# Row-maximum search at one product per key tile, and concept sums with the probabilities stationary

### What does this kernel compute?

```python
# x: (8, 512, 64, 64) float32, n = 4096 pixels, latent 64, 256 concepts; conv1x1 scales w by 1/sqrt(fan-in)
th, ph, g = conv1x1(x, w_theta), conv1x1(x, w_phi), conv1x1(x, w_g)       # (8, 64, 4096)
lat = softmax_rows(th^T ph) @ g^T          # 4096 x 4096 scores a batch, never stored
lat = lat.reshape(B, 64, 64, 64)           # memory order kept, axes reinterpreted
sa_out = gamma_sa * conv1x1(lat, w_o) + x
enc = conv1x1(sa_out, w_theta)
lat2 = softmax_rows(enc^T concepts^T) @ concepts
lat2 = lat2.reshape(B, 64, 64, 64)
out = gamma_moca * conv1x1(lat2, w_o) + sa_out
```

### What does the change do?

Of the search, each tile now has one product: in blocks 1 to 6, tiles 0 to 25 take entries 6 to 31 of the next block, and tiles 26 to 31 take entries 0 to 5 of the block after it. Block 0 still lays all 32 of block 1 over 26 tiles and adds six of block 2; block 6 has only 26 and block 7 none. `tile_max` has two halves for that, the bank of an entry goes by the parity of block and entry, and the shift row lies in bank j % 2 and is made in tile 26, not 27. The load of a block's search queries is issued at the head of the block, takes only the 64 high rows, and in the projection waits for those rows alone, which ScalarE now writes first. In the concept attention the two sum products with the values stationary (65 rows out, 512 columns), ScalarE's copy and the four transposes are replaced by eight products with the probabilities stationary and 65 columns, which leave their result in `side_bank[1]` as the normalization wants it; some waits on `clat_ready` are added because that bank is now held until then. In the projection TensorE's wait on `lat_ready` moves from the first product of g to the first use of `side_bank[1]`.

```diff
-SHIFT_STEP = 27
-SEARCHED = [min(SEARCHES, -(-(t + 1) * SEARCHES // 26)) for t in range(KEYTILES)]
+
+
+NEXT = 26
+HURRIED = [-(-t * SEARCHES // NEXT) for t in range(NEXT + 1)]
+
+
+def searches(j, t):
+
+    if t >= NEXT:
+        return [(j + 2, t - NEXT)] if j + 2 < BLOCKS else []
+    if j == 0:
+        return [(1, i) for i in range(HURRIED[t], HURRIED[t + 1])]
+    return [(j + 1, t + KEYTILES - NEXT)] if j + 1 < BLOCKS else []
...
-        tile_max = sb("tile_max", [PART, SUBS, BLOCKS])
+        tile_max = sb("tile_max", [PART, 2, SUBS, BLOCKS])
...
             def load_search_q(b, j, parity):
-                sp.dma_start(raw(search_q[:, parity, :]), raw(queries_flat[:, q_cols(b, j)]))\
+                sp.dma_start(raw(search_q[0:64, parity, :]), raw(queries_flat[0:64, q_cols(b, j)]))\
                   .then_inc(search_q_loaded[parity], 16)
...
                     if j < 2:
-                        sp.wait_ge(low_ready, b * BLOCKS + j + 1 + FIRST)
+                        sp.wait_ge(queries_high, b * BLOCKS + j + 1)
                         load_search_q(b, j, j)
...
             def attend(b, j, side):
+                if j < BLOCKS - 2:
+                    load_next(b, j)
                 if j == 0:
                     load_side_lat(b, j, side)
                 if side >= 2:
@@ -349,8 +364,6 @@
                 load_side_mix(b, j, side)
                 if j > 0:
                     store_lat(b, j - 1)
-                if j < BLOCKS - 2:
-                    load_next(b, j)
                 if j < BLOCKS - 1:
                     load_side_lat(b, j + 1, side)
                 if side >= 1:
...
                 act.wait_ge(thetaphi_ready, kb + 1)
+                nc.scalar.activation(queries_flat[0:64, q_cols(b, j)], tp[0:64, :], ACT.Copy)\
+                    .then_inc(queries_high, 1)
                 nc.scalar.activation(keys_high[0:64, block_cols(j)], tp[64:128, :], ACT.Copy)
                 nc.scalar.activation(keys_high[64:128, block_cols(j)], tp[64:128, :], ACT.Copy)
-                nc.scalar.activation(queries_flat[0:64, q_cols(b, j)], tp[0:64, :], ACT.Copy)
                 nc.scalar.activation(queries_shift[0:64, block_cols(j)], tp[0:64, :], ACT.Copy)\
                     .then_inc(high_ready, 1)
...
-                nc.scalar.activation(queries_shift[64:65, block_cols(j)], max_bank[0][0:1, :], ACT.Copy)\
+                nc.scalar.activation(queries_shift[64:65, block_cols(j)], max_bank[j % 2][0:1, :], ACT.Copy)\
...
-                    if t == SHIFT_STEP + LEAD - 1 and not last:
+                    if t == NEXT + LEAD - 1 and not last:
...
+            nc.vector.memset(raw(search_q[64:128, :, :]), 0.0)
...
-                    turned = banks[0][:, 0:SUBS * (LATENT + 1)].rearrange("p (s c) -> p s c", s=SUBS)
-                    dve.wait_ge(csums_turned, n1 + 1)
+                    turned = banks[1][:, 0:SUBS * (LATENT + 1)].rearrange("p (s c) -> p s c", s=SUBS)
+                    dve.wait_ge(csums_ready, n1 + 1)
...
-                done = 0
                 for t in range(KEYTILES):
                     add_probs(b, j, t)
-                    if not last:
-                        for i in range(done, SEARCHED[t]):
-                            take_max((n + 1) * SEARCHES + i, tile_max[:, i % SUBS, i // SUBS:i // SUBS + 1],
-                                     max_bank[i % 2])
-                        if done < SEARCHES == SEARCHED[t]:
-                            finish_max(n + 1)
-                        done = SEARCHED[t]
+                    for to, i in searches(j, t):
+                        take_max((b * BLOCKS + to) * SEARCHES + i, tile_max[:, to % 2, i % SUBS, i // SUBS:i // SUBS + 1],
+                                 max_bank[(to + i) % 2])
+                        if i == SEARCHES - 1:
+                            finish_max(b * BLOCKS + to)
...
-            def search(kb, parity, i):
-
+            def search(b, j, i):
+
+                kb = b * BLOCKS + j
                 entry = kb * SEARCHES + i
-                pe.wait_ge(max_taken, entry - 1 + SEARCH_BANKS)
-                mm(max_bank[i % 2][:, :], search_q[:, parity, (i % SUBS) * PART:(i % SUBS + 1) * PART],
+                if i == 0:
+                    pe.wait_ge(search_q_loaded[j % 2], 16 * (b * (BLOCKS // 2) + j // 2 + 1))
+                    pe.wait_ge(max_taken, entry + SEARCH_BANKS)
+                elif i == 1:
+                    pe.wait_ge(shift_taken, kb)
+                else:
+                    pe.wait_ge(max_taken, entry - 1 + SEARCH_BANKS)
+                mm(max_bank[(j + i) % 2][:, :], search_q[:, j % 2, (i % SUBS) * PART:(i % SUBS + 1) * PART],
                    keys_high[:, (i // SUBS) * BLOCK:(i // SUBS + 1) * BLOCK], start=True, stop=True)\
                     .then_inc(max_ready, 1)
...
-                    last = mm(max_bank[0][0:1, s * PART:(s + 1) * PART], row_max[:, s:s + 1], neg_ident[:, :],
+                    last = mm(max_bank[kb % 2][0:1, s * PART:(s + 1) * PART], row_max[:, s:s + 1], neg_ident[:, :],
...
+                if isinstance(j, int) and j == 0:
+                    pe.wait_ge(lat_ready, b * BLOCKS + FIRST)
...
                 if step in ("sums 0", "sums 1"):
+
+
                     t = int(step[-1])
                     pe.wait_ge(cprobs_ready, CTILES * (n1 + 1))
-                    mm(banks[1][0:LATENT + 1, :], cvalues[:, t, :], lane.cprobs[:, t, :],
-                       start=t == 0, stop=t == CTILES - 1).then_inc(csums_ready, 1)
-                if step == "turn":
-                    pe.wait_ge(csums_copied, n1 + 1)
                     for s in range(SUBS):
-                        last = nc.tensor.transpose(banks[0][:, s * (LATENT + 1):(s + 1) * (LATENT + 1)],
-                                                   lane.csums_t[:, s * PART:(s + 1) * PART],
-                                                   ident[0:LATENT + 1, 0:LATENT + 1])
-                    last.then_inc(csums_turned, 1)
+                        last = mm(banks[1][:, s * (LATENT + 1):(s + 1) * (LATENT + 1)],
+                                  lane.cprobs[:, t, s * PART:(s + 1) * PART], cvalues[:, t, :],
+                                  start=t == 0 and s == 0, stop=t == CTILES - 1, skip_group_check=True)
+                    if t == CTILES - 1:
+                        last.then_inc(csums_ready, 1)
...
-                    if not last:
-                        if t == 0:
-                            pe.wait_ge(search_q_loaded[1 - parity], 16 * (b * (BLOCKS // 2) + (j + 1) // 2 + 1))
-                        if done < SEARCHED[t]:
-                            search(kb + 1, 1 - parity, done)
-                        if t == SHIFT_STEP:
-                            shift_row(kb + 1)
+                    beside = searches(j, t)
+                    for to, i in beside[:1]:
+                        search(b, to, i)
                     ahead = t + LEAD
                     if ahead < KEYTILES or not last:
                         if ahead == KEYTILES:
@@ -1011,20 +1021,22 @@
                             score(b, j, ahead)
                         else:
                             score(b, j + 1, ahead - KEYTILES)
+                    if t == NEXT and not last:
+                        shift_row(kb + 1)
                     if t == 0:
                         pe.wait_ge(sums_copied, kb + FIRST)
                     pe.wait_ge(probs_high_ready, n + 1)
                     mm(sum_bank[:, :], values[:, t, :], probs_high[:, t % NE, :], start=t == 0, stop=False)
-                    if not last:
-                        for i in range(done + 1, SEARCHED[t]):
-                            search(kb + 1, 1 - parity, i)
-                        done = SEARCHED[t]
+                    for to, i in beside[1:]:
+                        search(b, to, i)
...
+                        elif side == 1 and PE_TURN[t] == 0:
+                            pe.wait_ge(clat_ready, kb - BLOCKS + FIRST)
...
-                        if PE_OUTPUT[t] == 1:
+                        if PE_OUTPUT[t] == 0:
                             pe.wait_ge(clat_ready, kb - BLOCKS + 1 + FIRST)
...
+                elif b == 1:
+                    pe.wait_ge(clat_ready, BLOCKS + FIRST)
...
-PE_CONCEPT = {8: "enc", 12: "max", 15: "shift", 18: "scores 0", 19: "scores 1", 21: "sums 0", 22: "sums 1",
-              25: "turn"}
-ACT_CONCEPT = {11: "enc", 18: "shift", 22: "probs", 25: "sums"}
-DVE_CONCEPT = {10: "enc", 13: "max", 25: "normalize"}
+PE_CONCEPT = {8: "enc", 12: "max", 15: "shift", 18: "scores 0", 19: "scores 1", 21: "sums 0", 22: "sums 1"}
+ACT_CONCEPT = {11: "enc", 18: "shift", 22: "probs"}
+DVE_CONCEPT = {10: "enc", 13: "max", 24: "normalize"}
```

More of the change, by code:

```diff
@@ L34, with __init__ @@
 class Lane:
-    def __init__(self, name, sem, lat_split, cqueries, cqueries_shift, crow_max, cprobs, csums_t, cinv,
+    def __init__(self, name, sem, lat_split, cqueries, cqueries_shift, crow_max, cprobs, cinv,
                  parts, mix_split, resid):
```

(23 more changed lines are left out.)

### Where does the old version spend its time?

How to read it: one execution, slowest core, us unless ns; L and a number is a source line. 1 busy time by engine, 2 the same in 40 slices (tenths; PEclk the granted TensorE clock), 3 DMA queues, 4 the chain that set the end, 5 groups by cost and what they waited for, 6 DMA issues and landing times.

```text
span 3823.2 us, 51772 instructions
## 1 busy us (share of the span) xinstructions
PE 3534.7 (92%) x15304; PEld 2593.3 (68%) x15304; DVE 3175.5 (83%) x5295; ACT 2790.2 (73%) x5185; POOL 2869.2 (75%) x2244
## 2 busy tenths in 40 slices
PE   6999999999999989999899999999999998999963
PEld 5666666666677767776677767777767776777632
DVE  6999688995899869997799968999689986999742
ACT  5777777876777868777677777877777786787720
POOL 2989768885788848888488876888678884888800
PEclk9999999999999999999999999999999999999976
DMA  4000120002222241222322222222422223122266
GB/s 129 6 12 15 45 67 23 23 20 81 77 72 72 67 124 46 68 72 77 119 72 72 70 87 86 66 70 69 123 76 72 72 67 102 50 67 70 80 217 225
DMA packets 267978, 289.63 MB, mean 76 GB/s; under 512 B 144048, under 2 KB 144560, under 8 KB 267696
## 3 DMA queue, kind: packets, MB, share of 16 engines
q1 hardware_dynamic: 267696, 286.31, 24.7%
HBM read 168.82 MB, written 100.66 MB: 70 GB/s over the span
## 4 chain that ended last, share of the span: by engine, by line
PE 47%; DVE 26%; issue 14%; POOL 5%; ACT 4%; DMA 3%; SPq 1%; ACTq 0%; POOLq 0%; DVEq 0%
DVE total_bank L725 14%; PE score_bank L904 6%; PE sum_bank L1023 6%; PE score_bank L906 6%; PE sum_bank L1017 6%; DVE tile_max L673 5%; POOL probs_low L435 5%; PE max_bank L839 5%; PE score_bank L869 4%; PE side_bank L869 3%; PE side_bank L958 3%; DVE total_bank L719 3%; DVE crow_max L748 2%; ACT probs_high L535 1%; ACT probs L532 1%
## 5 line engine op out<-in xcount | busy, mean ns | idle before, releaser
L435 POOL TENSOR_TENSOR probs_low<-probs,probs_high 128x512 fp32r<-128x512 f32 x2048 | 2628.2, 1308 | 374.7 <-PE sum_bank L1023 260.0
L532 ACT ACTIVATE probs<-score_bank 128x512 f32<-128x512 f32 x2048 | 1234.9, 603 | 528.8 <-PE score_bank L906 373.4
L673 DVE TENSOR_REDUCE tile_max<-max_bank 128x1 f32<-128x512 f32 x1920 | 1291.9, 683 | 200.5 <-PE max_bank L839 173.7
L725 DVE TENSOR_TENSOR total_bank<-total_bank,probs 128x512 f32<-128x512 f32 x1856 | 1281.5, 690 | 75.8 <-ACT probs L532 49.8
L535 ACT ACTIVATE probs_high<-score_bank 128x512 fp32r<-128x512 f32 x2048 | 1232.6, 602 | 0.0
L1023 PE MATMUL sum_bank<-probs_low,values 128*128 128x512 f32 x2048 | 852.4, 416 | 27.8 <-POOL probs_low L435 18.3
L904 PE MATMUL score_bank<-queries,keys_high 128*128 128x512 f32 x2048 | 844.2, 412 | 18.5 <-ACT probs_high L535 6.4
L839 PE MATMUL max_bank<-keys_high,search_q 128*128 128x512 f32 x1792 | 791.7, 442 | 55.5 <-DVE tile_max L673 54.6
L1017 PE MATMUL sum_bank<-probs_high,values 128*128 128x512 f32 x2048 | 816.4, 399 | 1.9 <-ACT sums_t L507 1.8
L906 PE MATMUL score_bank<-queries_shift,keys_low 128*128 128x512 f32 x2048 | 813.7, 397 | 0.0
L1023 PEld LDWEIGHTS sum_bank<-probs_low,values 128*128 128x128 f32 x2048 | 384.5, 188 | 253.0 <-POOL probs_low L435 184.0
(11 more groups left out here) (158 smaller groups left out, 3326.4 us busy)
## 6 DMA issues: line engine op xcount, KB each, us to landing
x_in<-in_x SPq DMA_DIRECT2D x64, 1024.0 KB, 5.7
resid<-in_x SPq DMA_DIRECT2D x56, 1024.0 KB, 5.7
out<-resid SPq DMA_DIRECT2D x56, 1024.0 KB, 4.9
search_q<-queries SPq DMA_DIRECT2D x64, 256.0 KB, 2.7
lat_scratch<-parts SPq DMA_DIRECT2D x128, 128.0 KB, 2.6
side_split<-lat_scratch SPq DMA_DIRECT2D x120, 128.0 KB, 3.0
mix_scratch<-parts SPq DMA_DIRECT2D x120, 128.0 KB, 2.7
side_split<-mix_scratch SPq DMA_DIRECT2D x96, 128.0 KB, 3.0
```

Of the source, the lines that this page charges most:

```text
L435: nc.gpsimd.tensor_tensor(probs_low[:, t % NL, :], probs[:, t % NE, :], raw(probs_high[:, t % NE, :]), ALU.subtract).then_inc(probs_low_re ...
L532: nc.scalar.activation(probs[:, t % NE, :], score_bank[t % 2][:, :], ACT.Exp).then_inc(probs_ready, 1)
L673: nc.vector.reduce_max(out, searched[:, :], AX.X).then_inc(max_taken, 1)
L725: nc.vector.tensor_tensor(total[:, :] if t == KEYTILES - 1 else total_bank[:, :], total_bank[:, :], probs[:, t % NE, :], ALU.add).then_inc ...
```

### How fast was the old version?

| | before |
|---|---|
| timed runs, median (lowest to highest) | 3832.22 us (3829.38 to 3833.48) |
| profiled execution | 3824.95 us, span 3823.2 us |
| PE busy | 3534.7 us (92%), 15304 instructions |
| DVE busy | 3175.5 us (83%), 5295 instructions |
| POOL busy | 2869.2 us (75%), 2244 instructions |
| ACT busy | 2790.2 us (73%), 5185 instructions |
| granted TensorE clock, mean | 0.971 |
| chain that ended last | PE 47%, DVE 26%, issue 14%, POOL 5%, ACT 4%, DMA 3% |

### What did the forecast say?

The prediction took VectorE and TensorE to share the limit in blocks 0 to 6. Some 11 us a batch, 65 us for batches 2 to 7, 10 for batches 0 and 1, and the load made about 77 us: 3755 us, range 3695 to 3805.

### Faster or slower?

The edit saved 2.3% of the run time.

The changed kernel took 3742.19 us, the median of four runs (3738.35 to 3748.22), against 3830.8 us for the kernel before in the same comparison (3824.89 to 3833.48). The ratio is 0.9772, with a 95% interval of 0.9754 to 0.979: 2.3% faster, 88.6 us. The prediction was 3755 us in a range of 3695 to 3805.

The account below looks back on a forecast made before the run.

Parts of the forecast that it names:

- What bounds the kernel: Blocks 0 to 6 of a steady batch: VectorE and TensorE share the limit, some 45 us of work each; VectorE overbooked for 26 tiles.
- A block of 46.8 us: Blocks 1 to 5 of a steady batch: search laid evenly cuts each from 49.1 to about 46.8 us, 11.5 us together.
- the even laying: Attention blocks: one search product a tile; net with block 0 and shift row 65 us in batches 2 to 7, 10 in 0 and 1.
- the earlier shift row: Attention blocks: made one tile nearer to the last maximum, it gives back about 1 us in some blocks, say 3 us a batch.
- The concept sums about even: Concept attention: long products exchanged for short ones with many weight loads, about even on TensorE; the copy was off the path.
- The early load of the search queries: Projections: loading the search queries earlier saves perhaps 0.5 us a batch.
- The way to the other side: New waits stall TensorE over 3 us in every block; with longer block 0, about 3850 us; chance of slower by over 0.2%: 0.07.
- Blocks 0 and 6: Steady batch: block 0 loses 1.5 to 2 us by six more searches; block 6, with 26, takes about 45 us, gaining 4.

### Why the time came out near the forecast, and which steps were wrong

The kernel became 88.6 us faster, 3742.19 us from 3830.8, and the forecast was 3755. The main cause is two gains, of which the forecast had named one. The search laid at one product a tile evens out the load of VectorE, so that a block goes nearly at TensorE's pace: with the search alone put back into 26 tiles the kernel took 3804.96 us, 62.8 us slower. And TensorE waits less for the search queries in the projections, and runs less at the lower clock there: with that load put back the kernel took 3779.21 us, 37.0 us slower. A third part of the change, the new place of the concept normalization, took back some 23 to 32 us.

That the total came near is luck. The attention was expected to give 75 us and gave 40.0; the projections were expected to give about 4 us and gave 42.8. There is also a slip in the sum. Its own terms for a steady batch (11.5 us for five even blocks, 4 for block 6, 3 for the shift row, less 1.5 to 2 for block 0) add up to about 17 us, and it went on with 11. With 17 the total would have been some 114 us and the time some 3718.

- **What bounds the kernel.** The forecast was that VectorE and TensorE share the limit in blocks 0 to 6, and that VectorE is overbooked for 26 tiles. This held. With the search put back into 26 tiles, all else as changed, a block took 49.34 us in place of 48.05. With it laid evenly TensorE's share of the chain that ended last is 68%, where it was 47%. The forecast's 49.1 us for a block was read from windows that were not cut at the same instruction; so cut it is 48.77, and the last block 42.87 and not about 42.

- **A block of 46.8 us, some 75 us in all from the even laying.** The size failed, by a term left out of the sum. A block takes 48.05 us, 0.72 us less than before where 2.3 was forecast, and the attention as a whole got 40.0 us shorter. The forecast listed later waits only as the way to a slower kernel, and counted the earlier shift row as a gain of 1 us in some blocks. In fact TensorE loses 1.17 us in tile 26 of blocks 0 to 5, in each batch from 1 on: its first product of the next set (the 32 search products for one block) goes to the bank whose last maximum VectorE reduces late, behind 1.03 us of concept normalization. With the normalization alone moved back behind that maximum, the kernel took 3712.21 us, a block 47.34 us, and the attention was 72.1 us shorter than before (3024.0 to 2951.9). That is near the 75, but by other parts: batches 2 to 7 give 50 us of it where 65 were forecast, and the first two 22 us where 10 were. The remaining 0.5 us of a block over 46.8 is not separated. A gain of the earlier shift row does not show: with the search in 26 tiles and all else as changed, a block took 0.57 us more than before.

- **The concept sums about even.** For the products this held: with the old sums and the normalization in its old place the attention takes 2952.1 us, with the new sums and the same place 2951.9. But the swap as it was made cost time, since the result was ready earlier and the normalization was moved up with it. With the old form and its places put back the kernel took 3715.63 us, 26.6 us faster than as changed.

- **The early load of the search queries worth 0.5 us a batch.** This step failed by about ten times. The projections got 42.8 us shorter, 5.3 us a batch. With the load put back to its old time and size, and ScalarE's copies in their old order, the kernel took 3779.21 us, 37.0 us slower, 4.6 us for each of eight batches. The forecast never looked at the trace there. The kernel before has gaps of 2.73 to 3.32 us on TensorE at the first search product of a batch, 25.9 us in all, which became 6.8 us. In six of the eight batches the granted clock fell after the gap, as in the one between batches 4 and 5: 0.76 and 0.81 of full over two stretches of 4 us, so part of the time at 1.2 GHz in place of 2.4, and four products took 1.82 us in place of 1.09. From that search product to the next projection's first product it was 6.28 us before (2279.67 to 2285.95) and is 4.72 us (2221.36 to 2226.08): there the clock adds 1.6 us to the 2.2 us of wait. That the clock falls after idling is also how the Trainium skill has it ("TensorE: Matmul & The Clock Gate", section "Part 1: The HAM clock gate"): two levels, 1.2 and 2.4 GHz, by how busy the engine has been. The trace agrees on the levels and, in most batches, on the fall: with the load late, one stretch of 4 us stood at 0.50 throughout, but after a gap of 3.29 us in the kernel before the clock stayed at 1.00.

- **The moved wait on the last block's result.** The forecast had no term for it. With the wait put back the kernel took 3752.44 us, 10.2 us slower by the medians and 16 us by the ratios, with intervals that overlap. Its gap was 0.73 us, seven times, 5 us in all. But the wait for the search queries got 5.9 us shorter in turn, so most of the loss is time at the lower clock, some 67 us in the projections where it was 51. Its size is not settled: between kernels with the same code the projections differ by up to 7.8 us.

- **The way to the other side.** The forecast named waits around the end of a set that would stall TensorE for over 3 us a block. Such a stall exists and is 1.17 us. It stands one product earlier than named, at the first search product of the next set and not the second, and the normalization is in it by standing ahead of the last maximum. A stall of 3 us in 56 blocks would be 168 us, which on top of 3755 is some 3920 us and not the 3850 of the forecast. When only the bank was changed, so that the next set's first product found a free one, the kernel took 3721.78 us, and 0.61 us of the wait moved to the shift row, which needs the same late maximum. The Trainium skill has the advice that bears on this in "Perfetto Trace Analysis", section "Optimizing Tensor Performance": independent matmul groups should rotate through different PSUM banks so that reading out one overlaps the next. The rotation broke only where one set passes into the next, and a block's time fell from 48.05 to 47.39 us when it was mended. Both mendings together, of the bank and of the normalization's place, were not tried.

- **Blocks 0 and 6, and the tail.** Block 0, from first addition to first addition, went from 48.0 to 49.6 us, as forecast (1.5 to 2 us longer); 0.7 us of that goes with the normalization's place (48.9 us with it moved back). Block 6 went from 48.8 to 46.5 us, 2.3 us and not 4. The tail got 3.8 us shorter, for which there was no term; in the six other kernels it took 191.8 to 196.5 us, so this is within their spread.

### What carries over to other kernels?

When a change touches several stages, price each of them from its own stretch of the trace, the short stages too: a gap of 3 us that comes once a batch, mostly with the slow clock after it, was worth 37 us here, and evening out 56 blocks 63 us. When a result becomes ready earlier, do not move its consumer up without asking what stands behind it in that engine's order; place side work behind the operation that releases the busiest engine. Where two buffers alternate, check that they also alternate at the seam between two sets.

### What had not been expected of the hardware

- A gap of 3.32 us on TensorE was followed by two stretches of 4 us with granted clocks of 0.76 and 0.81, and a gap of 3.63 us by a stretch of 4 us at 0.50; a gap of 1.16 us in the same place left it at 1.00. So a wait can cost more than its length: in that batch 2.2 us of wait and 1.6 us of slower products. The length of the gap alone does not decide it. A gap of 3.29 us in another batch was followed by 1.00, and one of 0.73 us, with the wait put back, by 0.57.
- The load of the search queries became half as large (128 KB in place of 256) and yet took longer from issue to landing in the median, 4.4 us where it was 2.7. The size is not the reason. The load now stands at the head of an attention block. Of the 48 loads there, 30 are issued some 0.6 us behind the 1024 KB store of the output, and these take 4.8 to 6.1 us; the 18 without such a store ahead take 2.2 to 2.4 us. With all 256 KB loaded at the same place it is 4.5 to 6.6 us behind a store and 2.2 to 3.1 us elsewhere. No run moved the store alone. In the projections the load took longer too, 3.2 us in the median where it was 2.3, so there it gains by being issued earlier.
- Four float32 products with 128 x 128 weights and 65 columns (8 instructions in the trace) take TensorE as long as one with 128 x 65 weights and 512 columns (2 instructions): 1.12 us against 1.10 us, the search product behind them included, for half of a block's concept sums.
